# Deformable convolution stage: products copied earlier in ScalarE's program, and the bilinear weighing divided differently between ScalarE and VectorE

**Profiler page.** The page is one execution under the profiler, slowest core; times in us unless marked ns, Lnnn a source line. Parts: engine busy times, 40 slices in busy tenths (PEclk is TensorE's granted clock), DMA queues, the critical chain, the costliest instruction groups (busy, mean ns, idle before and its releaser), DMA issues. The chain is left out here.

```text
span 1732.6 us, 17340 instructions; the slowest of 8 cores (1653.2 to 1732.6 us)
## 1 busy us (share of the span) xinstructions
PE 1206.5 (70%) x6224; PEld 434.6 (25%) x6224; DVE 1061.1 (61%) x1594; ACT 913.9 (53%) x1784; POOL 991.9 (57%) x446
## 2 busy tenths in 40 slices
PE   3797999999999999999999887776435245300001
PEld 1532222222222222222222211455324122100001
DVE  4486778777768767787777654333425355356358
ACT  2576666666666666666666775223424344424244
POOL 0205888778878778788778300043718628438750
PEclk9998999999999999999999999787766567655555
DMA  8522000000000000000000000067786869676641
GB/s 249 126 54 65 1 10 1 1 10 1 1 9 1 1 10 1 10 1 1 10 0 1 1 1 0 22 179 187 204 216 193 261 165 308 189 185 179 205 121 54
DMA packets 82470, 140.14 MB, mean 81 GB/s; under 512 B 11170, under 2 KB 60806, under 8 KB 81103
## 3 DMA queue, kind: packets, MB, share of 16 engines
q0 software_dynamic: 23040, 75.52, 14.6%
q1 hardware_dynamic: 58047, 62.98, 13.8%
q10 hardware_dynamic: 1296, 0.53, 0.1%
HBM read 92.55 MB, written 46.45 MB: 80 GB/s over the span
## 5 line engine op out<-in xcount | busy, mean ns | idle before, releaser
L488 DVE TENSOR_REDUCE mx<-ps 128x1 f32<-128x512 f32 x896 | 547.6, 682 | 195.8 <-PE ps L592 195.6
L545 PE MATMUL ps<-staged_b,kk 99*128 99x512 f16 x1024 | 385.0, 387 | 29.4 <-ACT probs L446 9.0
L592 PE MATMUL ps<-kk,staged_b 96*128 96x512 f16 x896 | 345.9, 387 | 26.4 <-DVE mx L488 18.4
L1080 POOL DMA_INDIRECT wide<-tap_table,widx x144 | 152.5, 1059 | 353.2 <-issue 308.3
L1003 PE MATMUL ps<-wc,kk 128*128 128x128 f32 (+2 forms) x640 | 182.7, 442 | 196.5 <-issue 91.1
L446 ACT ACTIVATE probs<-ps,escale 128x512 f32<-128x512 f32 x344 | 210.1, 703 | 110.7 <-PE ps L545 110.6
L446 ACT ACTIVATE wide<-ps,escale 128x512 f32<-128x512 f32 x344 | 210.1, 702 | 105.9 <-PE ps L545 105.7
L446 ACT ACTIVATE halves<-ps,escale 128x512 f32<-128x512 f32 x336 | 205.0, 703 | 107.0 <-PE ps L545 107.0
L1109 ACT ACTIVATE wide<-wide,wall 128x128 f32<-128x128 f32 x288 | 93.0, 390 | 211.4 <-DMA wide<-tap_table,widx 150.2
L431 POOL TENSOR_TENSOR wide<-wide,halves 128x2048 f32<-128x2048 f32 x40 | 181.1, 4527 | 23.0 <-ACT halves L446 21.0
L431 POOL TENSOR_TENSOR wide<-wide 128x2048 f32<-128x2048 f32 x37 | 167.6, 4530 | 39.1 <-ACT wide L446 36.6
(11 more groups left out here) (154 smaller groups left out, 1415.2 us busy)
## 6 DMA issues: line engine op xcount, KB each, us to landing
tap_table<-x SPq DMA_DIRECT2D x12, 960.0 KB, 10.3
tap_table<-staged_b SPq DMA_DIRECT2D x20, 448.0 KB, 5.5
tap_table<-staged_b SPq DMA_DIRECT2D x8, 960.0 KB
tap_table<-x SPq DMA_DIRECT2D x12, 448.0 KB, 5.7
wide<-in_x SPq DMA_DIRECT2D x4, 1024.0 KB, 11.7
x<-in_x SPq DMA_DIRECT2D x2, 2048.0 KB
qk_parts<-halves SPq DMA_DIRECT2D x16, 256.0 KB, 5.5
staged_b<-qk_parts SPq DMA_DIRECT2D x24, 128.0 KB, 3.4
```

Source lines behind the costliest of these rows:

```text
L488: nc.vector.reduce_max(mx[:, i // CHUNKS, i % CHUNKS:i % CHUNKS + 1], bank, AX.X).then_inc(mx_read, 1)
L545: nc.tensor.matmul(SB[u % len(SB)], kst[0:ROWS, h, jt * P:(jt + 1) * P], qbuf[k % 2][0:ROWS, h, :], start=True, stop=True).then_inc(s_full, 1)
L592: nc.tensor.matmul(bank, qbuf[(k + 1) % 2][0:3 * DH, h, t * P:(t + 1) * P], kst[0:3 * DH, h, j * NC:(j + 1) * NC], start=True, stop=True). ...
L1080: nc.gpsimd.indirect_dma_start(corners[u % NCORN], None, tables[tap], bass.IndirectOffsetOnAxis(ap=indices[:, u:u + 1].bitcast(U32), axis=0))\
```

**Starting point.**

- median of the timed runs: 1734.09 us (1715.67 to 1766.15)
- the profiled execution: its own time, its span: 1734.36 us, 1732.6 us
- spans of the eight cores: 1653.2 to 1732.6 us
- VectorE, ScalarE, GpSimd busy over the span: 1061.1, 913.9, 991.9 us
- gathers on GpSimd (line 1080): 288, 310.2 us busy
- 16 DMA engines' mean busy share, stretches of 40 us from 1180 to 1540 us: 0.67, 0.79, 0.81, 0.64, 0.95, 0.57, 0.93, 0.86, 0.69
- the same, 1540 to 1660 us: 0.62, 0.64, 0.65
- granted TensorE clock, the same 12 stretches: 0.80, 0.76, 0.67, 0.66, 0.59, 0.67, 0.71, 0.63, 0.59; 0.50, 0.50, 0.50

**Task.**

```python
# layer 0: x = x + attention(group_norm(x))           (not touched by the change)
# layer 1: x = x + group_norm(deformable_conv(group_norm(x)))
def _deform_sample(x, w_off, b_off):
    off = _conv2d(x, w_off, b_off, PAD)                # 2 offsets for each of 9 taps and pixel
    ...
    y0 = jnp.floor(py); x0 = jnp.floor(px)
    wy = py - y0; wx = px - x0
    w00, w01, w10, w11 = (1-wy)*(1-wx), (1-wy)*wx, wy*(1-wx), wy*wx
    v = gather(y0, x0)*w00 + gather(y0, x1)*w01 + gather(y1, x0)*w10 + gather(y1, x1)*w11
    return v
y = jnp.einsum('bckhw,ock->bohw', v, w.reshape(O, C, K * K)) + b
```

**Change tried.** The list COPIED puts the copies of a tap's products ahead of the scaling of groups four to five places earlier (all 80 stand ahead of group 41, not 46). ScalarE scales only corner 0 of the four (ACT_CORNERS = 1) and VectorE weighs corners 1, 2 and 3 in one instruction of 1536 elements a partition, not 1024. The groups are written as a list of sizes, all of them 4, so that which tiles form a group stays as it was; buffers and semaphores are addressed in another way but keep their number and size.

```diff
+GROUP_TILES = (4,) * 72
-ACT_CORNERS = 2
+ACT_CORNERS = 1
-COPIED = ((0, 8), (2, 9), (7, 16), (16, 32), (28, 48), (46, 80))
+COPIED = ((0, 9), (3, 16), (11, 32), (23, 48), (41, 80))
...
-        pflat = [sb(f"probs{i}", [P, HEADS * NC])[:, :] for i in range(2)] + [quarter[0], quarter[3]]
+        both = sb("probs", [P, 2 * HEADS * NC])
+        pflat = [both[:, i * HEADS * NC:(i + 1) * HEADS * NC] for i in range(2)] + [quarter[0], quarter[3]]
...
-        blocks = quarter + pflat[0:2] + [halves[:, i * 4 * ST * 2 * P:(i + 1) * 4 * ST * 2 * P].bitcast(F32)
-                                         for i in range(2)]
-        corners = [blocks[i // ST][:, i % ST * 4 * P:(i % ST + 1) * 4 * P] for i in range(NCORN)]
+        areas = [wide[:, 0:N], wide[:, N:2 * N], both[:, :], halves[:, :].bitcast(F32)]
+        PER = NCORN // len(areas)
+        corners = [areas[i // PER][:, i % PER * 4 * P:(i % PER + 1) * 4 * P] for i in range(NCORN)]
...
+        FIRSTS = [sum(GROUP_TILES[:g]) for g in range(len(GROUP_TILES) + 1)]
+
         def blends(g):
-            return 3 * min(g, TILES // ST) + 4 * max(0, g - TILES // ST)
+            return sum(3 if first < TILES else 4 for first in FIRSTS[:g])
+
+        def group_of(u):
+            return max(g for g, first in enumerate(FIRSTS[:-1]) if first <= u)
+
+        def wait_gathered(engine, g):
+            for u in range(FIRSTS[g], FIRSTS[g + 1], ST):
+                engine.wait_ge(gathered[u % NCORN // ST], 16 * ST * (u // NCORN + 1))
...  GpSimd
-                        if g >= len(blocks) and u % ST == 0:
-                            pool.wait_ge(blend_chain, blends(g - len(blocks) + 1))
+                        if u >= NCORN and u % ST == 0:
+                            pool.wait_ge(blend_chain, blends(group_of(u - NCORN) + 1))
...  ScalarE
-                        act.wait_ge(gathered[g % len(blocks)], 16 * ST * (g // len(blocks) + 1))
-                        for u in range(g * ST, (g + 1) * ST):
+                        wait_gathered(act, g)
+                        for u in range(FIRSTS[g], FIRSTS[g + 1]):
                             for q in range(ACT_CORNERS):
...  VectorE
-                        far, near = group[:, :, ACT_CORNERS:4, :], group[:, :, 0:ACT_CORNERS, :]
-                        rates = weights[:, ACT_CORNERS:4, first:first + ST].rearrange("p q t -> p t q")
-                        nc.vector.tensor_tensor(far, far, rates.unsqueeze(3).to_broadcast([P, ST, 4 - ACT_CORNERS, P]),
+                        far, near = group[:, :, 2:4, :], group[:, :, 0:2, :]
+                        rates = weights[:, ACT_CORNERS:4, first:first + tiles].rearrange("p q t -> p t q")
+                        weighed = group[:, :, ACT_CORNERS:4, :]
+                        wait_gathered(dve, g)
+                        nc.vector.tensor_tensor(weighed, weighed,
+                                                rates.unsqueeze(3).to_broadcast([P, tiles, 4 - ACT_CORNERS, P]),
                                                 ALU.mult).then_inc(blend_chain, 1)
                         dve.wait_ge(scaled, g + 1)
                         dve.wait_ge(blend_chain, blends(g) + 1)
                         nc.vector.tensor_tensor(far, far, near, ALU.add).then_inc(blend_chain, 1)
```

More of the change, by code:

```diff
@@ L1053, in convolve @@
         def convolve():
-            GROUPS_IN = GATHERS // ST
+            GROUPS_IN = len(GROUP_TILES)
+            LAST = GATHERS - TILES
             TURNED = banks[0:4]
@@ L1071, in _ @@
                         tap, tile = divmod(u, TILES)
-                        g = u // ST
                         if tile == 0:
@@ L1082, in _ @@
                             bass.IndirectOffsetOnAxis(ap=indices[:, u:u + 1].bitcast(U32), axis=0))\
-                            .then_inc(gathered[g % len(blocks)], 16)
-                    for i in range(len(blocks)):
-                        pool.wait_ge(gathered[i], 16 * ST * GROUPS_IN // len(blocks))
+                            .then_inc(gathered[u % NCORN // ST], 16)
+                    for i in range(len(gathered)):
+                        pool.wait_ge(gathered[i], 16 * ST * GATHERS // NCORN)
                 @block.scalar
@@ L1126, in _ @@
                         scale_group(g)
-                        if g >= GROUPS_IN - TILES // ST + 2:
+                        while FIRSTS[max(0, g - 1)] >= LAST + (turned + 1) * CT:
                             copy_turned(turned)
@@ L1173, in _ @@
                     for n in range(CHUNKS):
-                        pe.wait_ge(blend_chain, blends((GATHERS - TILES) // ST + n + 1))
+                        pe.wait_ge(blend_chain, blends(group_of(LAST + n * CT) + 1))
                         if n >= len(TURNED):
@@ L1208, in _ @@
                     for g in range(GROUPS_IN):
-                        first = g * ST
-                        y = vsb[:, first % TILES:first % TILES + ST, :]
-                        group = blocks[g % len(blocks)].rearrange("p (t q c) -> p t q c", t=ST, q=4)
-                        far, near = group[:, :, ACT_CORNERS:4, :], group[:, :, 0:ACT_CORNERS, :]
-                        rates = weights[:, ACT_CORNERS:4, first:first + ST].rearrange("p q t -> p t q")
-                        dve.wait_ge(gathered[g % len(blocks)], 16 * ST * (g // len(blocks) + 1))
-                        nc.vector.tensor_tensor(far, far, rates.unsqueeze(3).to_broadcast([P, ST, 4 - ACT_CORNERS, P]),
+                        first, tiles = FIRSTS[g], GROUP_TILES[g]
+                        y = vsb[:, first % TILES:first % TILES + tiles, :]
+                        at = first % PER
+                        group = areas[first % NCORN // PER].rearrange("p (t q c) -> p t q c", q=4, c=P)[:, at:at + tiles, :, :]
+                        far, near = group[:, :, 2:4, :], group[:, :, 0:2, :]
[4 more added lines that the diff above has]
+                                                rates.unsqueeze(3).to_broadcast([P, tiles, 4 - ACT_CORNERS, P]),
                                                 ALU.mult).then_inc(blend_chain, 1)
@@ L1228, in _ @@
                             nc.vector.tensor_tensor(y, y, far[:, :, 0, :], ALU.add).then_inc(blend_chain, 1)
-                        if g >= GROUPS_IN - TILES // ST + 4:
+                        while FIRSTS[max(0, g - 3)] >= LAST + (stats + 1) * CT:
                             y_stats(stats)
```

**After the run.** Change in run time: -3.7%.

The changed kernel takes 1660.05 us (median; 1649.41 to 1671.34) against 1734.09 us: ratio 0.9628, 95% interval 0.9545 to 0.9711. Faster by 3.7%, between 2.9 and 4.6%.

The account below looks back on a forecast made before the run. The prediction took the loop of ScalarE copies, stores, GpSimd gathers and blending to set the pace, with GpSimd pausing for late stores. Its sum was 1734 - 60 (earlier copies) + 15 (longer multiply) = 1689 us, between 1650 and 1730 us.

Parts of the forecast that it names:

- two terms: In the tap loop: 60 us gained from earlier copies, 15 us lost to GpSimd being held up by the longer VectorE multiply.
- The order of the copies: Ahead of taps 1, 2, 4 and 6: earlier last copies let stores start 20 to 26 us earlier; gain taken as 60 us.
- the steps to the 60 us: 142 us of GpSimd pauses, some 95 us recoverable, capped at some 80 us by busy DMA engines, 60 taken.
- The longer multiply: VectorE's multiply, 1.22 to about 1.83 us, holds GpSimd up 0.2 to 0.6 us a group: 5 to 14 us, some 5 ahead.
- ScalarE's removed scalings: 288 ScalarE scalings of 0.39 us removed, said to lie off the path except where ScalarE lags behind the gathers.
- where ScalarE lags behind the gathers: The one exception, without a size, to the claim that the 288 removed ScalarE scalings lie off the path.
- The way to the other side: Stores beside gathers slow each other, gaps win 10 us, all 72 multiplies cost 44 us: 1768 us; slower by over 2%: 0.09.

**Why the prediction was right, and where it was wrong.**

The time was forecast at 1689 us, between 1650 and 1730 us, and faster. It came to 1660 us, inside the range but 29 us under the point. The main cause of the gain is the order: with the copies moved forward alone, quiet cores took 1600 us where the kernel before took 1659 and 1660 us. (Quiet are the cores of a die whose engines never idle without a wait that explains it, in the traces; on the chip of the experiments cores 0 to 3.) The 74 us between 1734 and 1660 us are not one effect, though. In quiet cores the whole change gives 33 us (1660 us before and 1627 us after, cores 0 to 3 on one chip), and this is a sum of two measured parts: the copies moved forward alone take off 59 to 60 us, and the new weighing alone adds 26 us (1659 to 1685 us). That the two parts, each measured without the other, add up to the whole leaves nothing for the rewritten addressing of groups and buffers, which all the kernels with a part of the change share. The rest, some 41 us, was won in the slowest core alone, which stood some 74 us above quiet cores before and some 33 us after. The two profiled executions say the same: of the 74 us between the slowest cores, 56 lie between the first gather and the last (544 to 488 us) and 17 behind the last (44.5 to 27.4 us); the quiet cores win some 29 us between the first gather and the last (481 to 489 us before, 454 to 459 us after).

With its two terms at their measured sizes in quiet cores the forecast would have read 1734 - 60 + 26 = 1700 us, inside the range too. The 40 us between that and the measured time come from the slowest core, for which it had no term; that they left the result inside the range is luck.

**The order of the copies is the main cause of the gain: confirmed, and its size too.** The forecast said that the last copies ahead of a tap stand behind scalings that wait for gathers, so that the stores start late and GpSimd stands still, and took 60 us for moving them. Moved alone they gave 59 to 60 us in quiet cores; the pauses fell from 87 us (18.3, 33.3, 16.9 and 18.1 us in the quickest core before) to 15 to 48 us. With the new weighing and the old order they stayed at 77 to 81 us, and with a shift of two groups instead of five they were 38 to 45 us. But the steps to the 60 us were not right. The forecast read 142 us of pauses in the slowest core and cut the gain to 80 us because the DMA engines were already 276 of 360 us busy. The quickest core had 87 us to lose, so the pauses themselves were the limit there, and the DMA engines were not. From the first gather to the last they moved the same 109 MB and were busy for 370 to 376 of 481 to 487 us before (cores 6 and 7) and for 351 to 366 of 417 to 437 us with the copies moved alone (cores 0 to 3). In a stretch in which the kernel before reached a share of 0.95 and 303 GB/s, 1340 to 1380 us, the changed kernel ran at 1.01 and 321 GB/s (slowest cores), and GpSimd had no pause there.

**The longer multiply holds GpSimd up: confirmed, but mis-sized.** The forecast gave it 0.2 to 0.6 us a group, for the 24 groups after the last pause and some 5 us ahead of it, 15 us in all. The price of a group was right: 6.17 us a group after, 5.74 us with the copies moved alone (56 groups each: 1251 to 1596.5 us, 1248 to 1569 us), 0.43 us more. The number of groups was wrong: the forecast took it that ahead of the last pause the pauses would swallow the price, and they do not. With the new weighing and the old order, where all four pauses stayed, the loss was 26 us; with the new order it was 23 us (1604 us when VectorE weighs two corners, 1627 us with three) and 27 us (1600 to 1627 us). The gathers of all nine taps, pauses left out, took 433 to 442 us with the new weighing and 387 to 411 us with the old in quiet cores, about 0.5 us for each of the 72 groups, and the pauses gave back only some 10 us of that. A likely reason, argued and not shown by a run of its own: the copies that end a pause stand behind scalings that wait for gathers, so slower gathers delay the end of the pause too. With VectorE weighing two corners again, corner 1 left unweighed and all else changed, the cores came back to 1604 us, so the multiply's length, and nothing else of the new weighing, makes this loss.

How the multiply does it is to be read gather by gather: of 70 that start beside VectorE's multiply in core 3 after, 68 end 0.82 us after the multiply ends, and the other two, which started within 0.03 us of it, took 0.95 us as if alone. With a multiply of 1.76 us, not 1.22 us, the mean of such a gather rose from 1.35 to 1.87 us. The Trainium skill, page "SBUF — State Buffer", section "SBUF: two separate sides", describes an exclusive lock on a pair of ports that a VectorE instruction with two SBUF inputs and a GpSimd instruction that reads SBUF hold against each other; the trace agrees for the gather that comes second, 68 of 70 times, but shows no wait the other way round: a VectorE add that starts beside a running gather keeps its 0.69 us. The same page, section "Who interferes with whom", infers that such a VectorE instruction leaves the making of DMA descriptors alone; the instructions of these indirect gathers are held up all the same, and the measurement decides. Which part of a gather's instruction waits, no run here shows.

**ScalarE's removed scalings cost nothing: right in quiet cores, wrong for the slowest core, where the forecast had priced them at zero.** The forecast named "where ScalarE lags behind the gathers" as the exception and put no time on it. In quiet cores zero is right (1604 us with one scaling a tile, 1600 us with two, the multiply alike). But the slowest core of the kernel before had three stretches in which ScalarE's instructions of 0.40 us started up to 2.5 us apart, waiting for nothing that the profile shows. In the last of them a group took ScalarE 12 to 13 us, twice the gathers' pace; GpSimd had to wait twice for 7.6 us, and the end of the program came 44.5 us after the last gather (1688.1 to 1732.6 us), where cores 0 and 1 have 28 us. Those two waits and the later end are 32 us, and the core's pauses ahead of taps 1, 2, 4 and 6 were 56 us longer than the quickest core's: together 88 us, about what separated it (1733 us) from that core (1653 us).

That half the scalings shrink this idle time is shown. In the eight profiles ScalarE's idle times of 0.3 to 4 us that no wait explains were added up from 1140 us on. In one die there are always none; in the other they come to 37 to 140 us a core in the three profiles with two scalings a tile (12 cores) and 0 to 33 us in the five with one (20 cores). How many of the 74 us that is worth is not shown cleanly. The slowest core was at 1653 us with the whole change and at 1679 us with the copies moved alone, though the latter is 27 us faster in quiet cores; with the new weighing alone it was at 1723 us where the kernel before was at 1746 us. But the kernel with the copies moved and three of four corners weighed, one of them by ScalarE, still had cores 4 to 7 at 1649 us and cores 0 to 3 at 1604 us, and the copies moved alone, measured twice, took 1681 and 1648 us in cores 4 to 7. One reason is that the spaced starts are not ScalarE's alone. They strike TensorE too, and in the slowest core of the changed kernel it is matmuls that start up to 3.2 us apart (1169 to 1191 and 1227 to 1250 us) that keep pauses of 19.5 and 31.1 us, where a quiet core has 6.1 and 11.0 us; the change does nothing about those. What makes the stretches stayed unknown. They come and go by die and chip (cores 0 to 3 in the profile before, cores 4 to 7 in all others).

**The way to the other side came about by half.** It had the stores, now beside the gathers, slow each other so much that the pauses hardly shrink; they shrank from 87 us to 14 to 20 us in quiet cores. It also had all 72 multiplies hold GpSimd up, for 44 us. They do, over all 72 groups: the gathers took some 37 us longer, of which shorter pauses gave about 10 us back.

**What to carry to other kernels.**

In a loop over engines, look at what stands in an engine's program ahead of the instruction that the next stage waits for: here copies that were ready stood behind scalings that waited for gathers, and moving them up by four to five groups was worth 3.6% in quiet cores, with no work saved. A wait hides a price only if what ends the wait does not pay that price too: here the pauses ended with copies that stand behind the slower gathers, and 26 us were lost with the pauses in place as well. Where the slowest core sets the time, read a quick core's trace beside it: work that is free in one may be on the path in the other.

**What the runs showed of the hardware.**

- An indirect gather's instruction on GpSimd takes 0.95 us alone and ends 0.82 us after a VectorE multiply or add on SBUF operands that is running when it starts (68 of 70 beside the multiply, in core 3 after). Four gathers and their 0.27 us gaps are 4.9 us when VectorE is idle, 5.74 us a group beside multiplies of 1.22 us and 6.17 us beside ones of 1.76 us.
- An engine can have stretches of some 20 to 70 us in which short instructions start 0.7 to 3.2 us apart with no wait in the profile: ScalarE's scalings of 0.40 us, TensorE's matmuls of 0.4 to 0.6 us. In one execution of the copies moved alone such idle times of ScalarE came to 66 to 118 us in the four cores of one die and to none in those of the other. Fewer instructions in such a stretch mean less of it (0 to 33 us a core with half the scalings). The cause was not found.
- The 16 DMA engines ran at a share of 1.01 and 321 GB/s over 40 us with stores and gathers together; a busy share of 0.95 at 303 GB/s before had been no ceiling.
